# A vision tower on one core: squares of the masked keys, and the keys' norms in four wide products

### Which function is being tuned?

```python
def _L0_attn_ref(x, W_qkv, W_proj, b_proj, temp):
    b, n, c = x.shape                      # 32, 36, 192
    h = temp.shape[0]; d = c // h          # 8, 24
    qkv = (x @ W_qkv).reshape(b, n, h, d, 3)
    q, k, v = (qkv[..., 0], qkv[..., 1], qkv[..., 2])
    q = q / jnp.linalg.norm(q, axis=1, keepdims=True)
    k = k / jnp.linalg.norm(k, axis=1, keepdims=True)
    attn = jnp.einsum('bnhd,bnhe->bhde', q, k) * temp
    attn = jax.nn.softmax(attn, axis=-1)
    y = jnp.einsum('bhde,bnhe->bnhd', attn, v).reshape(b, n, c)
    return y @ W_proj + b_proj

h = _L0_tok_ref(x, ...)                    # patches: LayerNorm, product with 768x192, LayerNorm
h = _layernorm(h + _L0_attn_ref(h, ...))
h = _layernorm(h + _L0_ffn_ref(h, ...))    # soft mixture: slots, 8 experts, combine
```

### What does the change do?

The squares of the keys are no longer taken from PSUM beside those of the queries: ScalarE squares the three masked copies in `km` at once into a new tile `sqk` (108x576). A tile of ones as the weights sums them in 4 products of 144 columns. The norms then wait for `square`, `take_qk` and `square_k`. All five engines' lists of calls are ordered anew; of these the diff shows the start.

```diff
@@ -137,7 +137,9 @@
         NK = 3
         qp = sb("qp", [128, NK, HEADS, 32])
         km = sb("km", [128, NK, GI, D])
-        sq = sb("sq", [128, 2, 2, HEADS, 32])
+        sq = sb("sq", [128, 2, HEADS, 32])
+        sqk = sb("sqk", [128, 2, GI, D])
+        ones = sb("ones", [128, 32])
         lnn = sb("lnn", [128, 2, NN])
         rn = sb("rn", [128, 2, NN])
         rqt = sb("rqt", [128, 2, 2, GI])
@@ -297,6 +299,7 @@
         r_ready = sem("r_ready")
         qkvp_ready = sem("qkvp_ready")
         sq_ready = sem("sq_ready")
+        sqk_ready = sem("sqk_ready")
         qk_ready = sem("qk_ready")
         nrmp_ready = sem("nrmp_ready")
         lnn_ready = sem("lnn_ready")
@@ -429,14 +432,14 @@
-            load_token_weights(0); load_norm1(); load_token_weights(1); load_x(0); load_turned(0)
-            load_x(1); load_turned(1); load_turned(2); load_x(2); load_turned(3); load_ident()
-            load_imgsel(); load_norm2(); load_qkv(); load_turned(4); load_x(3); load_x(4); load_rows()
...
+            load_norm1(); load_token_weights(0); load_token_weights(1); load_turned(0); load_x(0)
+            load_ident(); load_turned(1); load_x(1); load_turned(2); load_norm2(); load_turned(3)
+            load_x(2); load_qkv(); load_turned(4); load_imgsel(); load_x(3); load_x(4); load_turned(5)
+            load_turned(6); load_x(5); load_rows(); load_attention(); load_x(6); load_slots(); load_x(7)
...
@@ -516,20 +519,20 @@
             def norms(g):
                 n, ni = tokens(g), images(g)
                 pe.wait_ge(sq_ready, g + 1)
+                pe.wait_ge(sqk_ready, g + 1)
                 if g == 0:
                     pe.wait_ge(imgsel_in, 16)
+                    pe.wait_ge(cleared, 6)
                 if g >= 1:
                     pe.wait_ge(lnn_ready, g)
                 for m in range(2):
                     for j in range(4):
-                        pe.matmul(nrmq(g)[32 * j:32 * j + 32, m, 0:ni], sq[0:n, g % 2, 0, 4 * m + j, :],
+                        pe.matmul(nrmq(g)[32 * j:32 * j + 32, m, 0:ni], sq[0:n, g % 2, 4 * m + j, :],
                                   imgsel[0:n, 0:ni], start=True, stop=True, tile_position=(0, 32 * j))
-                for i in range(ni):
-                    for j in range(4):
-                        mm = pe.matmul(nrmk(g)[32 * j:32 * j + 32, :, i, :],
-                                       imgsel[0:n, i:i + 1].broadcast_to([n, 32]),
-                                       sq[0:n, g % 2, 1, j::4, 0:DH], start=True, stop=True,
-                                       tile_position=(0, 32 * j))
+                k2 = sqk[0:n, g % 2, 0:ni, :].rearrange("p i (m j e) -> p j m i e", m=2, j=4)
+                for j in range(4):
+                    mm = pe.matmul(nrmk(g)[32 * j:32 * j + 32, :, 0:ni, :], ones[0:n, :], k2[:, j],
+                                   start=True, stop=True, tile_position=(0, 32 * j))
                 mm.then_inc(nrmp_ready, 1)
 
             def gram(g):
@@ -675,25 +678,25 @@
-            token(3); turn_h(1); qkv(0); token(4); qkv(1); norms(0); gram(0); turn_h(2); token(5)
-            token(6); qkv(2); norms(1); gram(1); mix(0); turn_h(3); token(7); turn_h(4); qkv(3)
-            norms(2); gram(2); project(0); turn_h(5); token(8); qkv(4); mix(1); gram(3); norms(3)
-            turn_h(6); project(1); qkv(5); mix(2); gram(4); norms(4); turn_h(7); project(2); qkv(6)
-            mix(3); norms(5); gram(5); turn_h(8); project(3); qkv(7); norms(6); mix(4); norms(7)
-            gram(6); turn_xn(0); project(4); logits(0); qkv(8); mix(5); gram(7); norms(8); turn_l(0)
...
+            token(3); turn_h(1); qkv(0); token(4); qkv(1); gram(0); norms(0); token(5); turn_h(2)
+            token(6); turn_h(3); qkv(2); norms(1); gram(1); mix(0); token(7); qkv(3); gram(2); norms(2)
+            token(8); turn_h(4); project(0); norms(3); turn_h(5); qkv(4); mix(1); gram(3); turn_h(6)
+            project(1); qkv(5); mix(2); norms(4); turn_h(7); project(2); qkv(6); mix(3); gram(4)
+            norms(5); turn_h(8); project(3); qkv(7); mix(4); norms(6); gram(5); turn_xn(0); project(4)
+            logits(0); qkv(8); mix(5); norms(7); gram(6); turn_l(0); turn_xn(1); project(5); qkv(9)
...
@@ -977,56 +980,56 @@
-            mean_shares(); token_weights(); x_stats(0); x_moments(0); token_offset(); x_stats(1)
-            token_out(0); token_stats(0); x_moments(1); token_moments(0); token_out(1); token_stats(1)
-            token_moments(1); ln2_norm(0); ln2_norm(1); x_stats(2); x_moments(2); token_out(2)
-            token_stats(2); token_moments(2); x_stats(3); x_moments(3); x_stats(4); x_moments(4)
...
+            mean_shares(); token_weights(); x_stats(0); token_offset(); x_moments(0); x_stats(1)
+            token_out(0); x_moments(1); token_stats(0); token_moments(0); token_out(1); token_stats(1)
+            ln2_norm(0); token_moments(1); ln2_norm(1); x_stats(2); x_moments(2); token_out(2)
+            token_stats(2); x_stats(3); token_moments(2); x_moments(3); x_stats(4); token_out(3)
...
@@ -1051,7 +1054,7 @@
                     act.wait_ge(cleared, 6)
                 if g >= 2:
                     act.wait_ge(nrmp_ready, g - 1)
-                act.activation(sq[0:n, g % 2, :, :, 0:DH], qkp(g).rearrange("p j (h d) -> p j h d", h=HEADS),
+                act.activation(sq[0:n, g % 2, :, 0:DH], qkp(g)[:, 0, :].rearrange("p (h d) -> p h d", h=HEADS),
                                ACT.Square).then_inc(sq_ready, 1)
 
             def take_qk(g):
@@ -1067,6 +1070,13 @@
                 act.activation(qp[0:n, g % NK, :, 0:DH], qkp(g)[:, 0, :].rearrange("p (h d) -> p h d", h=HEADS),
                                ACT.Copy).then_inc(qk_ready, 1)
 
+            def square_k(g):
+                n, ni = tokens(g), images(g)
+                act.wait_ge(qk_ready, g + 1)
+                if g >= 2:
+                    act.wait_ge(nrmp_ready, g - 1)
+                act.activation(sqk[0:n, g % 2, 0:ni, :], km[0:n, g % NK, 0:ni, :], ACT.Square).then_inc(sqk_ready, 1)
+
             def take_v(g):
                 i0, ni = g * GI, images(g)
                 act.wait_ge(qkvp_ready, g + 1)
@@ -1153,26 +1163,28 @@
-            take_h(0); take_h(1); take_qk(0); take_v(0); square(0); norm_logs(0); take_h(2)
-            norm_roots(0); take_v(1); take_qk(1); square(1); exp_e(0); square(2); norm_logs(1)
-            norm_roots(1); take_v(2); take_qk(2); take_h(3); take_h(4); square(3); norm_logs(2)
-            norm_roots(2); take_qk(3); take_h(5); take_v(3); exp_e(1); take_v(4); take_qk(4); square(4)
-            norm_logs(3); exp_e(2); norm_roots(3); take_h(6); take_qk(5); square(5); take_v(5)
...
+            take_h(0); take_h(1); square(0); take_qk(0); take_v(0); square_k(0); square(1); norm_logs(0)
+            norm_roots(0); take_qk(1); square_k(1); take_h(2); take_v(1); take_h(3); exp_e(0); square(2)
+            norm_logs(1); take_qk(2); norm_roots(1); take_v(2); square_k(2); take_qk(3); norm_logs(2)
+            norm_roots(2); square_k(3); take_v(3); square(3); exp_e(1); take_h(4); norm_logs(3)
+            take_h(5); norm_roots(3); take_v(4); take_qk(4); square(4); take_h(6); exp_e(2); square_k(4)
...
@@ -1182,7 +1194,8 @@
             pool.memset(halves[:, 0:1], 0.5)
             pool.memset(halves[:, 1:2], -0.5)
             pool.memset(wu[:, :, :], 0.0).then_inc(cleared, 1)
-            pool.memset(sq[:, :, :, :, :], 1.0)
+            pool.memset(sq[:, :, :, :], 1.0)
+            pool.memset(ones[:, :], 1.0)
             pool.memset(qp[:, :, :, :], 0.0).then_inc(cleared, 1)
             pool.memset(pr[:, :, :, :, :], 0.0).then_inc(cleared, 1)
             pool.memset(vT[:, :, :, TOK:TOK + 1], 1.0).then_inc(cleared, 1)
@@ -1256,22 +1269,22 @@
-            ln1_var(0); ln1_root(0); ln1_var(1); ln2_var(0); ln1_root(1); ln2_root(0); ln2_var(1)
-            ln2_root(1); ln1_var(2); ln1_root(2); ln2_var(2); ln2_root(2); row_sum(); ln1_var(3)
-            ln1_root(3); ln1_var(4); keep_h_gain(0); keep_h_offset(0); ln1_root(4); keep_h_gain(1)
...
+            ln1_var(0); ln1_root(0); ln1_var(1); ln1_root(1); ln2_var(0); ln2_root(0); ln2_var(1)
+            ln2_root(1); ln1_var(2); ln1_root(2); ln2_var(2); ln1_var(3); ln2_root(2); ln1_root(3)
+            ln1_var(4); ln1_root(4); ln2_var(3); ln2_root(3); q_scale(0); ln1_var(5); row_sum()
...
```

More of the change, by code:

```diff
@@ L430, in store @@
                              o4[0:tokens(g), g % NQ, :]).then_inc(out_done[g % NQ], 16)
-            load_token_weights(0); load_norm1(); load_token_weights(1); load_x(0); load_turned(0)
-            load_x(1); load_turned(1); load_turned(2); load_x(2); load_turned(3); load_ident()
-            load_imgsel(); load_norm2(); load_qkv(); load_turned(4); load_x(3); load_x(4); load_rows()
[L435 to L439, removed]
+            load_norm1(); load_token_weights(0); load_token_weights(1); load_turned(0); load_x(0)
+            load_ident(); load_turned(1); load_x(1); load_turned(2); load_norm2(); load_turned(3)
```

(160 more changed lines are left out.)

5 lines of the change are left out of this document (removed).

### What did one profiled run look like?

One profiled execution on the slowest core, in us unless ns is written; L12 is line 12 of the kernel. 1 busy time (PEld: TensorE's weight loads), 2 busy tenths in 40 slices (PEclk: granted clock), 3 DMA queues, 4 the chain that ended last, 5 costly groups with the idle time before them and its releaser, 6 DMA issues.

```text
span 114.1 us, 4793 instructions
## 1 busy us (share of the span) xinstructions
PE 102.0 (89%) x1775; PEld 89.5 (78%) x1775; DVE 89.6 (79%) x380; ACT 62.6 (55%) x211; POOL 53.1 (47%) x125
## 2 busy tenths in 40 slices
PE   6899989999999996999989695999999979999910
PEld 6799979989898985898878685889877858988600
DVE  0529576866999769969658797999998897999960
ACT  4000023619194937595773756698867795459370
POOL 8800542489865884913608332120330331067780
PEclk9999999999999999999999999999999999999985
DMA  3999997985931001011000431100000000001332
GB/s 86 245 341 406 352 382 163 331 313 129 331 109 37 1 0 38 0 35 35 6 3 9 97 90 35 40 0 11 0 6 0 6 0 3 0 6 50 96 100 65
DMA packets 8554, 11.28 MB, mean 99 GB/s; under 512 B 2357, under 2 KB 5877, under 8 KB 8533
## 3 DMA queue, kind: packets, MB, share of 16 engines
q1 hardware_dynamic: 8533, 11.00, 30.6%
HBM read 9.22 MB, written 0.88 MB: 89 GB/s over the span
## 4 chain that ended last, share of the span: by engine, by line
PE 60%; DVE 15%; issue 9%; POOL 7%; ACT 3%; DMA 2%; POOLq 1%; SPq 0%; DVEq 0%
PE ps L477 7%; PE ps L565 5%; PE ps L505 5%; PE ps L556 5%; PE ps L508 4%; PE ps L661 4%; PE ps L503 3%; PE ps L590 3%; PE ps L542 3%; PE ps L631 3%; PE ps L529 3%; PE ps L488 2%; DMA gb<-in_ln_gb 2%; PE ps L576 2%; PE ps L456 2%
## 5 line engine op out<-in xcount | busy, mean ns | idle before, releaser
L477 PE MATMUL ps<-wc,xT 128*128 128x192 f32 x108 | 18.7, 327 | 0.0
L477 PEld LDWEIGHTS ps<-wc,xT 128*128 128x128 f32 x108 | 17.5, 190 | 0.1
L1043 ACT ACTIVATE hT<-ps,b,g 128x128 f32<-128x128 f32 x18 | 7.3, 465 | 16.7 <-PE ps L488 16.7
L1243 POOL TENSOR_SCALAR mv<-mv 108x1 f32<-108x1 f32 (+1 forms) x11 | 2.8, 251 | 21.1 <-DVE mv L853 21.0
L1065 ACT ACTIVATE km<-ps,imgsel 108x192 f32<-108x192 f32 (+1 forms) x32 | 11.1, 421 | 2.4 <-PE ps L512 2.4
L1054 ACT ACTIVATE sq<-ps 108x384 f32<-108x384 f32 (+1 forms) x11 | 5.5, 500 | 7.8 <-PE ps L512 7.7
L661 PE MATMUL ps<-wu,hb 128*96 128x192 f32 (+1 forms) x44 | 8.8, 330 | 0.5 <-DVE hb L932 0.4
L565 PE MATMUL ps<-wp,yT 128*108 128x192 f32 (+1 forms) x44 | 9.2, 332 | 0.0
L723 DVE BATCH_NORM_STATS2 st<-xs 128x6 f32<-128x384 f32 x18 | 9.0, 542 | 0.0
L505 PE MATMUL ps<-wqk,hT 128*108 128x192 f32 (+1 forms) x44 | 9.0, 326 | 0.0
L1248 POOL TENSOR_TENSOR r<-mv,halves 108x2 f32<-108x2 f32 (+1 forms) x11 | 8.2, 747 | 0.5
(11 more groups left out here) (116 smaller groups left out, 300.4 us busy)
## 6 DMA issues: line engine op xcount, KB each, us to landing
xs<-in_x SPq DMA_DIRECT2D x9, 384.0 KB, 7.1
xT<-in_x_t SPq DMA_DIRECT2D x9, 384.0 KB, 7.1
out<-o SPq DMA_DIRECT2D x10, 81.0 KB
wt<-in_w_tok SPq DMA_DIRECT2D x2, 288.0 KB, 3.4
wqk<-in_w_qk SPq DMA_DIRECT2D x1, 192.0 KB, 5.5
wp<-in_w_proj SPq DMA_DIRECT2D x1, 192.0 KB, 11.1
wd<-in_w_down SPq DMA_DIRECT2D x1, 192.0 KB
z<-h SPq DMA_DIRECT2D x2, 81.0 KB
```

Source lines behind the costliest of these rows:

```text
L477: mm = pe.matmul(tokp(t), xT[:, o + kc * 128:o + (kc + 1) * 128], wc[:, kc, :], start=kc == 0, stop=kc == KC - 1)
L1043: ins = act.activation(hT[:, f, t * 128:(t + 1) * 128], htp(t)[:, f, :], ACT.Identity, bias=b2[:, f:f + 1], scale=g2[:, f:f + 1])
```

### How fast was the old version?

| | before |
|---|---|
| median of 3 runs (range) | 115.49 us (115.33 to 116.55) |
| profiled execution: its own time / its span | 115.89 us / 114.1 us |
| busy: TensorE products / weight loads | 102.0 us (89%) / 89.5 us (78%) |
| busy: VectorE / ScalarE / GpSimd | 89.6 (79%) / 62.6 (55%) / 53.1 us (47%) |
| chain that ended last, by engine | TensorE 60%, VectorE 15%, issue 9%, GpSimd 7%, ScalarE 3%, DMA 2% |
| granted TensorE clock, mean | 0.984 of full speed |

### Faster or slower?

New time over old: 0.9703, so faster.

The kernel after takes 112.34 us (median of 4 runs, 112.03 to 112.76) against 116.02 us before (115.33 to 116.91): ratio 0.9703, 95% interval 0.9658 to 0.9748, so 3.0% faster. The profiled execution took 112.18 us, its span is 110.4 us against 114.1.

A forecast was written before the change was run, and what follows sets the result against it. TensorE was taken to bound the kernel from 24 to 79 us, where norms and grams are formed. Sum: 115.5 - 1.2 (TensorE's saving) + 0.4 (later norms) = 114.7 us, range 112.6 to 116.9.

The forecast's parts named there:

- the new order of loads and of the start: Reordered loads, start and DVE and POOL calls: taken as worth nothing, at best -0.2 us for luck, not counted.
- The misread line: TensorE's 2.1 us idle before the keys' norms, from which the forecast argued that the new order hides most added waiting.
- The term of TensorE: Keys' norms in 4 products instead of 12: about 0.15 us for each of 11 groups, 1.7 us, 1.2 counted.
- The term of ScalarE: Squares per group: 384 columns shrink to 192, one of 576 is new; +0.50 us a group, 5.5 us in all.
- The price of the later norms: Norms wait for four copies and the new square, near 2 us after queries and keys' product; 0.4 us charged.
- the strongest case: Longer chain makes scores late; VectorE, then mix wait about 0.3 us in 8 groups: 116.9 us; slower by over 1%: 0.26.

### Why the time fell by 3.7 us, and where the prediction was wrong

The kernel went from 116.02 to 112.34 us (ratio 0.970, 0.966 to 0.975), 0.3 us below the range that the prediction allowed (114.7 us, 112.6 to 116.9). The direction was right; the reason given for it was not, so that a gain was forecast at all is luck.

**The main cause.** Before, TensorE stopped three times between 58 and 70 us, for 0.56, 1.02 and 1.34 us, in the middle of calls whose operands were there. The stops lay 124 and 125 weight loads apart, each load with its product, and are best read as the ends of 16 KB loads of instructions that the next load had not caught up with. The kernel before with 70 more records ahead, by 36 tiny products for one of the warm-up products at the start, had none of these stops and took 114.10 us (ratio 0.987, 0.981 to 0.993): 1.5 us, close to half of the gain, from their place in the stream alone. With 14 more records the stops came 14 weight loads earlier in the work, behind 965, 1089 and 1214 weight loads as in the kernel before, though the same warm-up product was out. Each stop ended 2.3 to 2.6 us after a 16 KB packet had begun to move on the instruction queue; where there was no stop, with 70 more records, TensorE reached the same counts only 3.3 to 4.1 us after it. The kernel after has no such stop, and none with its stream shifted by half a load (112.05 us). That the stops are late loads of instructions rests on their spacing, their moving with the stream and these packets; when a load is asked for the trace does not show.

**The step that failed first: "the new order of loads and of the start I take as worth nothing".** With the new order alone and the old norms the kernel took 114.00 us (ratio 0.986, 0.977 to 0.994), 1.4% less than before, about half of the gain. It has no such stops between 58 and 70 us, lacks TensorE's wait of 1.2 us before the second mix, and starts 0.5 us earlier. The order and the shift remove the same stops, so their gains are not to be added.

**The misread line.** The prediction took TensorE's 2.1 us of idle time before the norms, put down to "issue", for squares that came late. The timeline would have told: the stops stand after 5 and 3 of 24 weight loads, and the squares of the first of the two were done at 62.94 us, ahead of norms that stopped at 63.4.

**The term of TensorE, 1.7 us in all with 1.2 counted: 0.2 us was there.** The kernel after with its keys' norms in twelve products again took 112.17 us, against 112.34 with four, and from the first transpose to the last product of queries and keys its TensorE took 52.5 us against 52.3. The term compared keys' norms followed by a mix (0.40 us) with a gram followed by norms (0.22 us), that is, calls with different followers. Of like with like, norms and gram took 0.66 us before and 0.64 after; ahead of a full-size product norms took 0.43 and 0.39. The streamed columns are the same in both.

**The term of ScalarE: right.** Forecast were 0.50 us more in each group and 5.5 in all; the rows give 0.54, and ScalarE's busy time rose by 4.9, from 62.6 to 67.5 us.

**The price of the later norms, 0.4 us in the sum and 2.2 us above it in the strongest case: the mechanism is real, its size hangs on the order.** With the new norms in the old order the kernel took 122.44 us, 6.3 above before: TensorE waited 5.5 us in three stops for the squares of keys. In the new order, where the norms stand later among other groups' calls, TensorE shows no idle time ahead of the keys' norms' products. So half of the change needs the other. The strongest case itself, late scores that make the mixes wait 0.3 us in each of 8 groups, did not come: the idle time ahead of the mixes' products fell from 1.2 to 0.0 us. (Its 116.9 us is also a slip: eight times 0.3 on 114.7 is 117.1.)

**Still open.** Old norms in the new order took 114.00 us, the whole change 112.34. The number of products is worth only 0.2 of this. The squares of keys taken from the masked copies, and what they let ScalarE and VectorE do earlier, are what is left; which wait carries it was not isolated. In the two traces, TensorE with the old norms is 0.6 us behind at the last product of queries and keys (68.31 against 67.72 us) and 1.35 behind at a transpose soon after (77.34 against 75.99), with new waits for VectorE and ScalarE between (0.33 and 0.17 us). The first transpose came at 15.94 to 17.94 us in the four traces of the old order and at 14.47 to 15.47 in the four of the new one: the order seems to bring it forward, but single executions of one order differ by 1.0 us and more.

### What carries over to other kernels?

Idle time put down to "issue" is two things: ahead of a call's first instruction it can be a wait, in the middle of a call with its operands there it can be a lack of instructions. If such stops recur at a fixed count of instructions, shift the stream by a few dummy instructions in idle time: it costs a run or two and tells how much is theirs. Price a short call only against one with the same follower, and price an operand that comes later in the order of calls that it will really meet.

### What did the runs show of the hardware?

- A TensorE stream of small products stopped as if it had outrun the supply of instructions: 131, 85 and 83 weight loads with their products in 1.6, 1.1 and 1.1 us were followed by stops of 0.56, 1.02 and 1.34 us, 124 and 125 weight loads apart.
- In two kernels seven such stops ended 2.3 to 2.6 us after a 16 KB packet had begun to move on the instruction queue.
- Thirty-six products without use, for one larger one, made a kernel 1.3% (1.5 us) faster.
- Twelve products of 48 columns and four of 144, on four groups of 32 array columns, took the same time: 112.17 and 112.34 us for the kernel.
- ScalarE's square of 108x576 took 699 ns, of 108x192 342 ns.
